# Perceiver layer on one core: a separate place for one partial product, and a new order of VectorE's work at two stage changes

### What does this kernel compute?

```python
x = x + xattn(layernorm(x), ctx_4096, ...)      # quantised product with the context
x = x + layernorm(x) @ (weight * block_mask).T  # block-masked product
# third part, FF = 7168, H = 2048, weights in {-1, 0, 1} as int32
gate_w = gate_t * gate_s[:, None]; up_w = up_t * up_s[:, None]; down_w = down_t * down_s[:, None]
hidden = silu(ln @ gate_w.T) * (ln @ up_w.T)
x = x + hidden @ down_w.T                       # ln = layernorm(x)
```

### What was edited?

Three things change. Product 1 of the second group (n = 1) is copied by ScalarE to a new tensor `early_copy` and no longer to `quad`'s tile 0, and ScalarE does it before the silu of the first group; VectorE's addition then reads from there, and itself waits until tile 0 has been read. VectorE makes T2 and T3 of the second group earlier (T2 before `c12(0)`, T3 after `hidden(0, 1)`), and the first group's `c11_add` comes before three of the operations that prepare x. At the change to down, T2 and T3 of the first step come before `hidden(last, 1)`, T4 and the next T1 come earlier, and a sum (`sum1(last - 1)`) later.

```diff
+            scope.enter_context(nc.sbuf_tensor("early21_end", [P, (len(SPLIT) - 12) * B * P], F32))
+            early_copy = scope.enter_context(nc.sbuf_tensor("early_copy", [P, 2, BANK], F32))
...
             def snapshot1(n, p):
                 act.wait_ge(m1_done, 2 * n + p + 1)
-                if n > 0:
+                if n > 1:
                     act.wait_ge(h1_ready, 2 * (n - 1) + p + 1)
-                nc.scalar.activation(quad_tile(0, p), q_bank[n % 2][p][:, :], ACT.Copy).then_inc(c11_part, 1)
+                to = early_copy[:, p, :] if n == 1 else quad_tile(0, p)
+                nc.scalar.activation(to, q_bank[n % 2][p][:, :], ACT.Copy).then_inc(c11_part, 1)
...
             nc.scalar.activation(xc[:, A22, :, 0, :], x22, ACT.Copy).then_inc(xs_hi, 1)
+            for p in range(2):
+                snapshot1(1, p)
...
             for n in range(QUADS):
                 last = n == QUADS - 1
-                if n > 0:
+                if n > 1:
                     for p in range(2):
                         snapshot1(n, p)
...
             def c11_add(n, p):
                 dve.wait_ge(m2_done, 2 * n + p + 1)
                 dve.wait_ge(c11_part, 2 * n + p + 1)
-                vec.tensor_tensor(quad_tile(0, p), p_bank[p][:, :], quad_tile(0, p), ALU.add).then_inc(c11_ready, 1)
+                if n == 1:
+                    dve.wait_ge(h1_ready, 2)
+                part = early_copy[:, p, :] if n == 1 else quad_tile(0, p)
+                vec.tensor_tensor(quad_tile(0, p), p_bank[p][:, :], part, ALU.add).then_inc(c11_ready, 1)
...
             x_sum(xs1, x21, x22, ALU.add)
+            for p in range(2):
+                c11_add(0, p)
             dve.wait_ge(xs_ready, 1)
             x_sum(xs2, x11, xs1, ALU.subtract)
             x_sum_low(S1, xs1, 1)
-
-            for p in range(2):
-                c11_add(0, p)
             x_sum(xs3, x11, x21, ALU.subtract)
...
             t1(1)
             c22(0)
+            t2(1)
             c12(0)
             hidden(0, 1)
+            t3(1)
             for n in range(1, QUADS - 1):
                 c21(n - 1)
-                t2(n)
+                if n > 1:
+                    t2(n)
                 hidden(n - 1, 0)
                 for p in range(2):
                     c11_add(n, p)
                 c11_merge(n)
-                t3(n)
+                if n > 1:
+                    t3(n)
                 t4(n)
...
             c12(last)
+            down_t2(0)
+            down_t3(0)
             hidden(last, 1)
-            sum1(last - 1)
             hid_low(0, S3)
-            down_t2(0)
             c21(last)
             hid_low(0, S4)
-            down_t3(0)
             hidden(last, 0)
+            down_t4(0)
             hid_low(0, A22)
-            down_t4(0)
+            down_t1(1)
+            sum1(last - 1)
             sum1(last)
-            down_t1(1)
```

### What did one profiled run look like?

One profiled execution on the slowest core, in us unless ns is written; L12 is line 12 of the kernel. 1 busy time (PEld: TensorE's weight loads), 2 busy tenths in 40 slices (PEclk: granted clock), 3 DMA queues, 4 the chain that ended last, 5 costly groups with the idle time before them and its releaser, 6 DMA issues.

```text
span 750.2 us, 11429 instructions
## 1 busy us (share of the span) xinstructions
PE 685.4 (91%) x4640; PEld 491.0 (65%) x4640; DVE 556.7 (74%) x648; ACT 291.0 (39%) x401; POOL 117.4 (16%) x183
## 2 busy tenths in 40 slices
PE   0639879999999899999999999999999999899985
PEld 0314334887778788888888888888884444344432
DVE  3777968998889876677677767777699888483335
ACT  1869967776454433233332333233344312000000
POOL 0001000002203233122321232212101110211110
PEclk9979998999999999999999999999999999999998
DMA  7999996999937999999999999999755896999941
GB/s 291 419 367 403 421 422 258 411 421 339 218 67 120 210 211 181 168 180 185 154 172 172 196 162 163 172 194 152 145 105 98 164 185 116 209 213 178 177 120 56
DMA packets 50082, 161.21 MB, mean 215 GB/s; under 512 B 4784, under 2 KB 5040, under 8 KB 41584
## 3 DMA queue, kind: packets, MB, share of 16 engines
q0 software_dynamic: 39232, 90.98, 65.4%
q1 hardware_dynamic: 10800, 69.53, 22.7%
HBM read 246.47 MB, written 2.10 MB: 331 GB/s over the span
## 4 chain that ended last, share of the span: by engine, by line
PE 75%; DVE 13%; ACT 5%; DMA 4%; issue 3%; POOL 0%; SPq 0%; DVEq 0%; POOLq 0%; ACTq 0%
PE bank L542 40%; PE bank L623 17%; PE bank L485 9%; PE bank L434 4%; DMA ring<-in_down 3%; PE bank L488 3%; ACT q L704 2%; DVE stats L912 1%; PE bank L427 1%; DVE conv L976 1%; DVE X L996 1%; DMA small<-in_x_zp 1%; DVE ring L1112 1%; DVE hid_a L1208 1%; ACT q L689 1%
## 5 line engine op out<-in xcount | busy, mean ns | idle before, releaser
L542 PE MATMUL bank<-xc,ring 128*128 128x256 f16 x2016 | 222.7, 273 | 2.3 <-ACT quad L799 2.3
L542 PEld LDWEIGHTS bank<-xc,ring 128*128 128x128 f16 x2016 | 197.2, 98 | 25.8 <-issue 3.1
L542 PE MATMUL bank<-xc,ring_odd 128*128 128x256 f16 x1024 | 113.9, 273 | 0.6 <-DVE ring_odd L1115 0.6
L542 PEld LDWEIGHTS bank<-xc,ring_odd 128*128 128x128 f16 x1024 | 100.1, 98 | 12.4 <-DVE ring_odd L1115 0.9
L434 PE MATMUL bank<-conv,xt 128*128 128x512 f16 x256 | 60.4, 399 | 19.5 <-DVE conv L976 19.4
L704 ACT ACTIVATE q<-raw,small 128x2048 uint8<-128x2048 f32 x32 | 64.0, 2085 | 0.1
L434 PEld LDWEIGHTS bank<-conv,xt 128*128 128x128 f16 (+1 forms) x256 | 26.0, 102 | 53.0 <-issue 26.9
L345 POOL DMA_DIRECT2D ring<-in_gate x28 | 20.3, 725 | 220.1 <-ACT raw L732 106.6
L384 POOL DMA_DIRECT2D ring<-in_down x56 | 29.7, 533 | 154.3 <-PE bank L623 132.9
L623 PE MATMUL bank<-ring,hid_a 128*128 128x512 f16 x224 | 49.2, 379 | 4.0 <-DMA ring<-in_down 2.9
L623 PE MATMUL bank<-ring,hid_c 128*128 128x512 f16 x224 | 49.7, 379 | 0.0
(11 more groups left out here) (136 smaller groups left out, 955.8 us busy)
## 6 DMA issues: line engine op xcount, KB each, us to landing
raw<-in_ctx SPq DMA_DIRECT2D x32, 1024.0 KB, 10.3
ring<-in_down POOLq DMA_DIRECT2D x56, 512.0 KB, 7.8
raw<-in_mask_t SPq DMA_DIRECT2D x16, 1024.0 KB, 11.6
raw<-in_w_t SPq DMA_DIRECT2D x15, 1024.0 KB, 9.9
ring<-in_gate POOLq DMA_DIRECT2D x28, 512.0 KB, 10.4
ring<-in_up POOLq DMA_DIRECT2D x28, 512.0 KB, 12.9
ring_odd<-in_gate POOLq DMA_DIRECT2D x26, 512.0 KB, 10.8
ring_odd<-in_up POOLq DMA_DIRECT2D x26, 512.0 KB, 13.0
```

The costliest lines, as they stand in the source:

```text
L542: last = nc.tensor.matmul(to[:, g * 2 * P:(g + 1) * 2 * P], w_block(n, x, p)[:, g, k, :], xc[:, c, k, :, :].rearrange("p h r -> p (h r)"), ...
```

### How fast was the old version?

| what | us |
|---|---|
| median of 3 runs | 755.34 (751.96 to 755.77) |
| the profiled execution's own time | 751.99 |
| its span in the profile | 750.2 |
| TensorE matmul busy | 685.4 (91%) |
| VectorE busy | 556.7 (74%) |
| ScalarE busy | 291.0 (39%) |
| GpSimd busy | 117.4 (16%) |

### What happened to the run time?

Faster: a run takes 0.57% less time than it did.

| | before | after |
|---|---|---|
| median of 20 runs | 753.85 us | 749.53 us |
| lowest, highest | 750.17, 758.26 | 747.09, 752.70 |
| profiled execution, its span | 751.99, 750.2 | 748.61, 746.8 |
| TensorE matmul busy | 685.4 | 685.4 |
| VectorE busy | 556.7 | 556.6 |

The ratio is 0.9943, with a 95% interval of 0.9925 to 0.9960: faster by 0.57%, or 4.3 us (interval 3.0 to 5.7 us). The forecast was 753.7 us, 0.2% faster. TensorE and VectorE do the same work in the same time; only waits have changed.

The account below looks back on a forecast made before the run. TensorE was taken to bound the kernel where the change acts; 0.7 us at gate/up's second group plus 1.0 at the change to down gave 1.7 us, or 0.2%: 753.7 us, between 750.8 and 756.3.

Parts of the forecast that it names:

- Where the wait lies: Gate/up's second group: TensorE's largest wait, 2.3 us for product 1's copy, goes; of 2.8 us there only about 0.7 comes off.
- The new chain: Gate/up's second group: from block B22's landing at 245.4, 12.6 us of steps until product 7's awaited copy ends near 258.1.
- ScalarE's table load of 1.28: Gate/up's second group: a 1.28 us step counted in full in the 12.6 us chain ahead of product 7.
- The change to down: Start of down: TensorE's 1.0 us wait for VectorE's T3 goes, since T2 and T3 come three operations earlier.
- The waits for down's transfers stay: In down: waits of 6.4 us stay, as the last low halves releasing the loads behind them follow TensorE's pace.
- The prediction's way to a slower kernel: Reordered VectorE queue delays the last low halves some 4 us, so down's transfers start later: about 759.3 us.

### Why was the prediction wrong?

The change made the kernel faster by 0.57% (753.85 to 749.53 us, medians of 20 runs), where 0.2% and 753.7 us had been forecast. The main cause is that TensorE reaches product 7 of gate/up's second group 2.47 us earlier, because a place of its own for product 1's copy and VectorE's earlier T2, T3 and first c11 additions come together. With this part alone the kernel took 750.40 us (ratio 0.9945), with the down part alone 753.62 (0.9990, an interval of 0.9975 to 1.0005).

**Where the wait lies: right.** The prediction looked for the gain in TensorE's waits at the second group: 2.3 us for the copy of product 1 (the row below, of the kernel before), 0.6 for T3, and 0.5 for the first group's c11 addition. Of these 3.35 us 1.05 are left after. The other 0.17 of the 2.47 us is the end of a matmul row that one wait fewer cuts off.

```profile
254.56 3.65 PE L542 MATMUL bank<-xc,ring 128*128 128x256 f16 x32 [2.25 <-ACT quad L799]
```

**The new chain: right in its order, wrong in its length.** The prediction let T2 wait for block B22 until 245.4 us (it started at 245.41) and followed T2, c12, merge, silu, hidden, T3, merge, silu and copies up to product 7, which should start near 258.1. It started at 256.43. The step that failed is the term "ScalarE's table load of 1.28": it was counted behind the merge, although it isn't. In this program the load has no wait of its own; the wait for the merge sits on the silu. So the load ran at 247.14, in ScalarE's idle time, and was over 0.5 us before the merge began. When a second wait was put in front of the silu, which moves the merge's wait to the load, product 7 came 1.25 us later and the kernel took 752.09 us. The chain from T2's start to product 7 took 12.36 us then, 11.02 without the second wait, and had been forecast as 12.7. The remaining 0.3 to 0.4 us are steps that overlap: behind T2 and T3 the next operation starts after 2.21 us, not 2.28, and the copies of products 5 and 6 start 0.95 us apart, not 1.09. The gain of gate/up was thus forecast as 0.7 us and was 2.5.

The trace of the kernel before could not tell this: there the load started at 247.72, when both ScalarE's copy and the merge were over. The only other load in that trace, at 13.35 us, does follow a wait, and the author took it for the rule.

```profile
246.08 0.69 DVE L1142 TENSOR_TENSOR quad<-quad 128x512 f32<-128x512 f32 x1
...
247.10 0.60 ACT L859 ACTIVATE quad<-bank 128x512 f32<-128x512 f32 x1 [4.64 <-PE bank L542]
```

```profile
13.35 1.28 ACT L685 ACT_TABLE_LOAD   x1 [13.35 <-DVE small L916]
```

The Trainium skill, "ScalarE: Activation LUTs", section "What ACT_TABLE_LOAD costs", gives 1283 ns for the load and 1380 ns of drain on top. The load agrees with the 1.28 us here. The drain doesn't show: the load starts 0.02 us after the copy ahead of it, the silu can follow 0.02 us behind it, and moving it onto the chain cost 1.25 us at product 7.

**The change to down: mechanism right, size a little off.** A wait of 1.0 us for T3 of the first step was to go, with nothing in its place. It went, but a wait of 0.5 us for T2 of the second step came. A second, shorter wait went with it that no row of TensorE's waits shows: in the kernel before, a weight load (PEld) waits for T2 of the first step, and the 32 matmuls of its row took 7.32 us, where 32 in the kernel after took 7.08.

```profile
568.14 1.41 PEld L623 LDWEIGHTS bank<-ring,hid_a 128*128 128x128 f16 x8 [0.57 <-DVE ring L1278]
...
580.14 1.22 DVE L1278 TENSOR_TENSOR ring<-ring 128x2048 f16<-128x2048 f16 x1
```

In the kernel after:

```profile
577.10 1.22 DVE L1289 TENSOR_TENSOR ring<-ring 128x2048 f16<-128x2048 f16 x1
```

VectorE has the same operations ahead of that second T2 in both kernels and reaches it 16.75 us after down's start, 17.42 before. TensorE, freed of the two earlier waits, now comes there first. In all this part made it 0.67 us earlier in the trace.

**The waits for down's transfers stay: nearly right.** They went from 6.4 to 5.9 us. The prediction's way to a slower kernel, that the last low halves come late, did not come true: the load that they release, of down's scales, moved from 638.70 to 635.66, with TensorE's 3.04 us.

**The base and the range.** The forecast stood on a median of three runs, 755.34 us, while 20 runs gave 753.85. The result lies below the stated range of 750.8 to 756.3 us. Of the 4.2 us between forecast and result 1.5 are this base and about 1.8 the gate/up part (2.47 us in place of 0.7). In down the waits for VectorE gave 0.3 us less than forecast and those for transfers about as much more; that the two cancel is luck. The last 0.9 us is not settled. The profiled spans differ by 3.4 us and the medians by 4.3, both within the interval of 3.0 to 5.7. Such a remainder can come from how often the clock falls in a run (below), but that this differs between the kernels wasn't shown. The same holds with the gate/up part alone: its ratio of 0.9945 is 4.1 us (interval 2.5 to 5.7), its median 3.5 us under that of the kernel before beside it, and its trace shows 2.4.

**Neither half is worth anything by itself.** With the copy's own place and VectorE's old order, T2 and T3 became the waits (1.1 and 1.5 us) and the kernel took 754.26 us (ratio 1.0004). With the new order and the old place, T3 delayed the hidden values that free the tile, the wait for the copy grew from 2.25 to 3.69 us, and the kernel took 755.82 us (ratio 1.0030, interval 1.0014 to 1.0046). At product 7 its trace shows a loss of only 0.27 us; the rest of the 2.1 us is not located.

### What carries over to other kernels?

When several chains end within 2 us of each other in front of a product, count each to its end before crediting or discarding a change: here one half gave nothing in the timed runs, the other was 0.3% slower, and together they gave about 0.5%. Before adding a table load to a chain, look in the trace at which instruction carries the wait: here the load without one ran in ScalarE's idle time (247.14, 2.5 us ahead of the silu), and an extra wait that was already met put it back on the path. Take differences from a point right ahead of the change (here the transposes), since earlier stages shifted by up to 1.7 us between runs.

### What did the runs show of the hardware?

The runs of one kernel differ by more than this change is worth: 750.17 to 758.26 us before, 747.09 to 752.70 after. The traces show one source of such differences. TensorE waits twice for down's transfers, about 3 us each, and after such a wait its granted clock can be at the lower of its two levels, 1.2 in place of 2.4 GHz. In the kernel with the down part alone, the granted clock of the stretches behind the first wait was 0.56, 0.59 and then 1.00 (columns: stretch, its length, busy us and count of PE, PEld, DVE, ACT and POOL, granted clock, DMA share, GB/s):

```profile
654.00:656.00 2.00, 2.00 (x6) 0.76 (x7) 1.90 (x3) 0.00 (x0) 0.00 (x0) 0.56 1.07 215
656.00:658.00 2.00, 2.00 (x7) 0.70 (x5) 2.00 (x3) 0.00 (x0) 0.00 (x0) 0.59 1.02 205
658.00:660.00 2.00, 2.00 (x11) 0.92 (x10) 2.00 (x4) 0.00 (x0) 0.00 (x0) 1.00 1.10 221
```

The 104 matmuls behind that wait took 24.31 us there, and 22.62 in the profiled executions of the kernels before and after, in which the clock stayed at 1.00 from 650 to 677 us. The kernel before, the kernel after and the one with the down part alone, in this order:

```profile
653.58 22.62 PE L623 MATMUL bank<-ring,hid_a 128*128 128x512 f16 x104 [2.92 <-DMA ring<-in_down]
```

```profile
650.45 22.62 PE L625 MATMUL bank<-ring,hid_a 128*128 128x512 f16 x104 [2.83 <-DMA ring<-in_down]
```

```profile
653.95 24.31 PE L623 MATMUL bank<-ring,hid_a 128*128 128x512 f16 x104 [2.90 <-DMA ring<-in_down]
```

The length of the wait alone didn't decide it: over seven profiles, waits of 2.79, 2.83 and 2.92 us were followed by 22.62 us, and waits of 2.75, 2.83 and 2.90 us by 24.03 to 24.31. With the copy alone the wait was 3.83 us, the clock of 650 to 677 us 0.87, and the same matmuls took 25.32 us. Behind the second wait (3.10 to 3.55 us) the clock fell every time: the first eight matmuls took 3.28 to 3.60 us, where eight at full clock take 1.89. This is the row of the kernel before, where the granted clock of 721 to 723 us was 0.50:

```profile
721.07 3.46 PE L623 MATMUL bank<-ring,hid_d 128*128 128x512 f16 x8 [3.43 <-DMA ring<-in_down]
```

So the first wait, of 3 us, cost its own length or up to 1.7 us more, and the traces don't show what decides it. Those 1.7 us are two fifths of what this change gained, so comparing two single runs of these kernels would say little. That the clock makes up the spread of the timed runs isn't shown: their mean granted clocks don't follow their times (0.976 for both 747.09 and 752.70 us of the kernel after).
